# Fused cross-attention and FP4 FFN: two low halves of VectorE and two copies of ScalarE change places

## The chip, the cores and the metric

The kernel runs on one core of a Trainium2 chip. Its time is the device time of one execution in microseconds (us). A profile of one execution shows each engine: TensorE (PE, its weight loads as PEld), VectorE (DVE), ScalarE (ACT), GpSimd (POOL) and SyncE (SP, which issues the DMAs).

## The reference

The input x is 4 x 2048 rows of 512 numbers. A layer norm, a cross-attention with 16 heads of 32 numbers over 77 masked keys, and a residual add come first. Then follow a second layer norm and a feed-forward part of 1408 inner columns whose inputs and weights are rounded to FP4 in blocks of 16.

```
def fp4_quant_dequant(x):          # along the last dim, BLOCK = 16
    scale = jnp.maximum(jnp.max(jnp.abs(xb), axis=-1, keepdims=True) / 6.0, 1e-12)
    q = _GRID[jnp.searchsorted(_MID, jnp.abs(xb / scale))] * jnp.sign(xb) * scale
...
x = x + xattn(layernorm(x), ctx, ctx, mask, Wq, bq, Wk, bk, Wv, bv, Wo, bo)
xq = fp4_quant_dequant(layernorm(x))
h = silu(xq @ q(w_gate).T) * (xq @ q(w_up).T)
x = x + fp4_quant_dequant(h) @ q(w_down).T
```

## The kernel before

The 8192 rows are 64 tiles of 128 rows. Several tiles are in work at once. A step s does one stage of each of seven tiles, which the code calls e, d, f, a, b, n and m for the tiles s-2 to s+4. Tile m gets its first layer norm, n its scores and softmax, b its weighted values (o), a its projection, residual, second norm and quantized x (xq), f its gate and up products and h, d the quantized h, and e the down product and the result.

The order on each engine is written out by hand in a function `step` of that engine; nothing is reordered later. `tiles` calls it for s = 1 to 3, then in a loop for s = 4 to 59, then for s = 60: 60 steps. A prologue and an epilogue, with orders of their own, stand around them. An engine takes its instructions in this order, and semaphores (`wait_ge`) hold an instruction until what it reads is there and what it overwrites is free.

A matrix operand that needs more bits than one 16-bit number is kept as a high and a low half. ScalarE makes the high half by a copy, VectorE the low half from the whole and the high one, and one DMA transposes both. For three operands of the end of a step that is:

- o of tile b: `normalised` (L1628, VectorE) makes o_sb; `o_high` (L1201, ScalarE) copies it; `half_low(o_h, ...)` (L1406, VectorE) makes the low half; `o_transposed` issues the DMA.
- the quantized x of tile a: `rescale(xj)` (L1506, VectorE) makes xq; `xq_high` (L1222, ScalarE) copies it; `half_rest(xq_h, ...)` (L1411, VectorE) makes the low half; `xq_transposed` issues the DMA, which chunk 0 of the next step's gate and up product waits for.
- the quantized h of tile d: `h_high` (L1213, ScalarE), then `half_rest(h_h, ...)` (L1411, VectorE), then `h_transposed`.

SyncE issues in each step, among others, the probabilities' first half, then xq, o, h and the probabilities' second half, in this order and in one queue.

The gate and up product of tile f is made in four chunks of 352 columns (L851). After each, ScalarE takes the silu (`silu_chunk`, L1141) and VectorE multiplies it with the up part (`h_chunk`, L1648, the h product). Chunk 0 of a tile also waits for the h product of chunk 3 of the tile before, since they share PSUM banks. VectorE starts the next step with `first_norm` and `top(hj)` behind that product.

Of the kernel before, what the change touches and what calls it, by code (L numbers as in the profile page):

```python
# [34 lines left out]
def at_least(eng, sem, value):  # L35

    if not isinstance(value, int) or value > 0:
        eng.wait_ge(sem, value)
# [35 lines left out]
def xattn_fp4_ffn_kernel(nc, x, ctx, mask, wq, bq, wk, bk, wv, bv, wo, bo, w_gate, w_up, w_down, out):  # L74
# [40 lines left out]
    with ExitStack() as es:  # L115
# [47 lines left out]
        xq_h = halves[:, 2].bitcast(F16)  # L163
# [21 lines left out]
        xn2, xv, o_sb, _, xq = (q_room[:, n, :] for n in range(5))  # L185
# [867 lines left out]
        def _(act):  # L1053
# [84 lines left out]
            def silu_chunk(f, c):  # L1138
                act.wait_ge(gu_ps, f * CHUNKS + (c + 1))
                at_least(act, h_done, f * CHUNKS + (c - 1))  # L1140
                act.activation(silu_g[:, c % 2, :], gate_ps[c][:, 0:CW], ACT.Silu, scale=w_back[:, GATE_UP:GATE_UP + 1]).then_inc(silu_done, 1)  # L1141
# [9 lines left out]
            def exponentials_first(n):  # L1151
                at_least(act, p1_lo, n)
                at_least(act, p1_again, n)
                act.wait_ge(s_max, 2 * n + 1)
                exponentials(0, range(GROUPS))
# [5 lines left out]
            def probabilities_high(n, pair):  # L1161
                act.wait_ge(exp_done, 3 * n + pair + 2)
                at_least(act, pT_loaded[pair], 16 * n)
                act.copy(p_h[:, pair, HI].rearrange("p (h k) -> p h k", k=P)[:, :, 0:KEYS],  # L1164
                         probs[:, pair * PAIR:(pair + 1) * PAIR, 0:KEYS])\
                   .then_inc(p_hi[pair], 1)
# [7 lines left out]
            def q_high(n):  # L1174
                act.wait_ge(q_ps, n + 1)
                act.copy(qT[:, HI], four(q_bank)).then_inc(qT_hi, 1)  # L1176

            def masked(n):
                act.wait_ge(mask_loaded, 16 * n + 16)
                act.wait_ge(s_clear, GH * n + GH)  # L1180
                act.activation(score_ps, mask_raw[:].unsqueeze(1).unsqueeze(1).to_broadcast([P, GH, GROUPS, KEYS]),
                               ACT.Identity, bias=MASKED, scale=-MASKED).then_inc(mask_ready, 1)

            def normed(m):
                act.wait_ge(ln1_rstd, m + 1)
                at_least(act, xn_lo, m)
                act.activation(xn, x_in, ACT.Identity, bias=ln1_shift, scale=ln1_rstd_sb)\  # L1187
                   .then_inc(xn_ready, 1)

            def normed_high(m):  # L1190
                act.wait_ge(xn_ready, m + 1)
                at_least(act, xnT_loaded, 16 * m)
                act.copy(xn_h[:, HI], xn).then_inc(xn_hi, 1)

            def h_codes(d):
                code(h_code[:], hv, h_val, d + 1, h_coded)
# [22 lines left out]
            def xq_high(a):  # L1219
                act.wait_ge(xq_ready, a + 1)  # L1220
                at_least(act, xqT_loaded, 16 * a)
                act.activation(xq_h[:, HI], xq, ACT.Copy, scale=1.0 / SPLIT).then_inc(xq_hi, 1)  # L1222

            def step(e, d, f, a, b, n, m):
                if n is not None:
                    q_high(n)
                    masked(n)
                if m is not None:
                    normed(m)
                    normed_high(m)  # L1230
                if d is not None:
                    h_codes(d)
                if f is not None:
                    silu_chunk(f, 0)
                if n is not None:
                    exponentials_first(n)
                    exponentials_second(n, range(2))
                    probabilities_high(n, 0)
                    exponentials_second(n, range(2, GROUPS))
                    probabilities_again(n, 0)  # L1240
                if a is not None:
                    normed_second(a)
                if f is not None:
                    silu_chunk(f, 1)
                if a is not None:
                    x_codes(a)
                if n is not None:
                    probabilities_high(n, 1)
                if b is not None:
                    o_high(b)  # L1250
                if f is not None:
                    silu_chunk(f, 2)
                if a is not None:
                    xq_high(a)
                if n is not None:
                    probabilities_again(n, 1)
                if d is not None:
                    h_high(d)
                if f is not None:
                    silu_chunk(f, 3)  # L1260
# [140 lines left out]
        def _(dve):  # L1401
# [236 lines left out]
            def half_rest(dst, whole, high_done, low_done, tile):  # L1638

                dve.wait_ge(high_done, tile + 1)  # L1640
                rest(dst[:, LO], whole, dst[:, HI], low_done, tile + 1)

            def h_chunk(f, c):

                if c == 0:
                    at_least(dve, h_val, f)
                dve.wait_ge(silu_done, f * CHUNKS + (c + 1))
                own.did(dve.tensor_tensor(h[:, c * CW:(c + 1) * CW], up_ps[c][:, 0:CW], silu_g[:, c % 2, :], ALU.mult),  # L1648
                        h_done, f * CHUNKS + (c + 1))
# [8 lines left out]
            def probabilities_low(n, pair):  # L1658
                dve.wait_ge(p_hi[pair], n + 1)
                high, whole = (p_h[:, pair, HI].rearrange("p (h k) -> p h k", k=P)[:, :, 0:LOW_AT],  # L1660
                               probs[:, pair * PAIR:(pair + 1) * PAIR, :])
                low(p_h[:, pair].rearrange("p s (h k) -> p h s k", k=P)[:, :, :, LOW_AT:STACK],
                    whole.rearrange("p h (s k) -> p h s k", s=2), high.rearrange("p h (s k) -> p h s k", s=2),
                    p_lo[pair], n + 1)
# [23 lines left out]
            def step(e, d, f, a, b, n, m):  # L1688
                if d is not None:
                    hj = h_job(d)  # L1690
                if a is not None:
                    xj = x_job(a)
                if m is not None:
                    first_norm(m)
                if d is not None:
                    top(hj)
                if m is not None:
                    first_norm_end(m)
                if d is not None:
                    scale_h(hj)  # L1700
                    row_top(hj, d)
                    row_inverse(hj, d)
                if n is not None:
                    q_low(n)
                if d is not None:
                    divide(hj)
                if m is not None:
                    half_low(xn_h, xn, xn_hi, xn_lo, m)
                if n is not None:
                    maximum(n, 0)  # L1710
                    maximum(n, 1)
                if a is not None:
                    residual(a)
                    second_norm(a)
                    second_norm_end(a)
                if f is not None:
                    h_chunk(f, 0)
                if d is not None:
                    snap(hj)
                    rescale_h(hj, d)  # L1720
                if n is not None:
                    probabilities_low(n, 0)
                if e is not None:
                    tile_out(e)
                if a is not None:
                    top(xj)
                    scale(xj)
                    inverse(xj)
                    divide(xj)
                if f is not None:  # L1730
                    h_chunk(f, 1)
                if b is not None:
                    sums_inverse(b)
                    normalised(b)
                if a is not None:
                    snap(xj)
                    rescale(xj)
                if n is not None:
                    probabilities_low(n, 1)
                if b is not None:  # L1740
                    half_low(o_h, o_sb, o_hi, o_lo, b)
                if f is not None:
                    h_chunk(f, 2)
                if a is not None:
                    half_rest(xq_h, xq, xq_hi, xq_lo, a)
                if d is not None:
                    half_rest(h_h, hq, h_hi, h_lo, d)
                if f is not None:
                    h_chunk(f, 3)
                own.restart()  # L1750
# [232 lines left out]
```

## Time and profile before

| | us |
|---|---|
| median of 3 runs | 1689.78 (1688.87 to 1690.37) |
| the profiled execution | 1687.9 |
| its span in the profile | 1686.1 |
| VectorE busy | 1488.0 (88%) |
| TensorE busy, matmuls | 1458.9 (87%) |
| ScalarE busy | 1263.8 (75%) |
| GpSimd busy | 393.8 (23%) |

The span is the time from the first to the last recorded instruction. Times within it count from its start. "Busy" is the time in which an engine executes; what an engine waits for is in other views.

### The profile page before, as it was taken

The numbers are of one execution on the slowest core, as the hardware profiler recorded it, in microseconds if no ns is written. First come the engines' busy times: TensorE is split into PE (matmuls) and PEld (weight loads), VectorE is DVE, ScalarE is ACT, GpSimd is POOL, SyncE is SP. The second block draws the span as 40 slices with busy tenths as digits, with TensorE's granted clock in tenths as the row PEclk, the third lists the DMA queues.
The fourth block names the chain that finished last, engine by engine and source line by source line (L and its number), as shares of the span: only waits on it lengthen the run. The fifth ranks groups of instructions, "written<-read, shape, count | busy, mean of one in ns | idle before, by whom it ended". The sixth has DMA issues, their size and how long they took to land.

```text
span 1686.1 us, 43867 instructions
## 1 busy us (share of the span) xinstructions
PE 1458.9 (87%) x15235; PEld 936.0 (56%) x15300; DVE 1488.0 (88%) x2436; ACT 1263.8 (75%) x2415; POOL 393.8 (23%) x635
## 2 busy tenths in 40 slices
PE   3655799999999999999999999999999999999686
PEld 3343455665556555566555666556665566655443
DVE  5799699999999999999999999999999999999775
ACT  4666677788777887778877788777787777887531
POOL 5232222222222222222222122221212212122120
PEclk7876899999999999999999999999999999999999
DMA  7545687777786777777777767787777777677624
GB/s 250 198 127 121 120 167 167 160 162 176 165 179 160 162 173 172 168 158 160 174 178 172 157 160 167 173 173 156 166 169 177 173 159 161 161 178 163 141 74 95
DMA packets 718018, 272.71 MB, mean 162 GB/s; under 512 B 667578, under 2 KB 669526, under 8 KB 717982
## 3 DMA queue, kind: packets, MB, share of 16 engines
q1 hardware_dynamic: 716814, 272.06, 70.3%
q10 hardware_dynamic: 1168, 0.20, 0.1%
q8 instruction: 19, 0.31, 0.1%
q14 instruction: 17, 0.14, 0.0%
HBM read 73.75 MB, written 34.86 MB: 64 GB/s over the span
## 4 chain that ended last, share of the span: by engine, by line
DVE 37%; ACT 33%; issue 18%; DMA 4%; PE 3%; another core or an unknown queue 1%; DVEq 1%; ACTq 1%; SPq 1%; POOL 0%; POOLq 0%
ACT probs L1147 12%; DVE h_room L1495 7%; DVE h_sc L1459 6%; ACT h_room L1213 5%; ACT p_h L1170 5%; ACT L1147 5%; DVE h_room L1648 4%; ACT silu_g L1141 3%; DVE h_sc L1491 3%; ACT q_room L1205 3%; DVE x_sc L1459 3%; DVE q_room L1628 3%; DVE ln_stats L1612 2%; PE psum L777 2%
## 5 line engine op out<-in xcount | busy, mean ns | idle before, releaser
L851 PE MATMUL psum<-wguT,t_room 128*128 128x352 f16 x4096 | 647.5, 314 | 94.5 <-DMA t_room<-halves 78.5
L851 PEld LDWEIGHTS psum<-wguT,t_room 128*128 128x128 f16 x4096 | 392.5, 98 | 318.5 <-issue 86.7
L777 PE MATMUL psum<-wdT,ph_room 128*128 128x512 f16 x1408 | 317.6, 382 | 8.5 <-DMA ph_room<-h_room 4.3
L1147 ACT ACTIVATE probs<-psum,neg_max 128x77 f32<-128x77 f32 x1024 | 234.8, 350 | 4.9 <-DVE neg_max L1654 4.2
L777 PEld LDWEIGHTS psum<-wdT,ph_room 128*128 128x128 f16 x1408 | 138.3, 98 | 177.4 <-issue 9.4
L686 POOL TENSOR_TENSOR io_room<-io_room,bo_all 128x512 f32<-128x512 f32 x64 | 82.6, 1290 | 595.9 <-DVE h_room L1648 568.7
L777 PE MATMUL psum<-t_room,wqT 128*128 128x128 bf16 x3072 | 198.4, 221 | 0.0
L777 PEld LDWEIGHTS psum<-t_room,wqT 128*128 128x128 bf16 x3072 | 187.8, 99 | 3.0
L777 PE MATMUL psum<-woT,t_room 128*128 128x512 bf16 x704 | 166.5, 386 | 12.2 <-issue 10.1
L1141 ACT ACTIVATE silu_g<-psum,w_back 128x352 f32<-128x352 f32 x256 | 139.7, 546 | 21.6 <-PE psum L851 20.7
L1065 ACT ACTIVATE h_code<-h_room 128x1408 f16<-128x1408 bf16 (+2 forms) x94 | 107.6, 1151 | 62.1 <-DVE h_room L1495 62.1
L1187 ACT ACTIVATE io_room<-io_room,ln_shift,ln_rstd 128x512 f32<-128x512 f32 x64 | 52.2, 815 | 128.7 <-POOL ln_shift L676 128.7
L1648 DVE TENSOR_TENSOR h_room<-psum,silu_g 128x352 f32<-128x352 f32 x256 | 132.9, 519 | 12.8 <-ACT silu_g L1141 12.6
L1411 DVE SCALAR_TENSOR_TENSOR h_room<-h_room 128x1408 f16<-128x1408 f16 x64 | 104.0, 1625 | 26.0 <-ACT h_room L1213 26.0
L676 POOL TENSOR_SCALAR ln_shift<-ln_mean_var,ln_rstd 128x1 f32<-128x1 f32 x128 | 117.6, 919 | 12.6
L777 PEld LDWEIGHTS psum<-woT,t_room 128*128 128x128 bf16 x768 | 71.0, 99 | 85.2 <-issue 6.3
L672 POOL TENSOR_TENSOR ln_var_eps<-ln_mean_var,eps 128x1 f32<-128x1 f32 x128 | 25.0, 196 | 395.7 <-DVE ln_mean_var L1678 338.3
L1406 DVE TENSOR_TENSOR p_h<-probs,p_h 128x624 bf16<-128x624 f32 x128 | 103.9, 812 | 15.2 <-ACT p_h L1164 15.1
L1506 DVE TENSOR_TENSOR h_room<-h_code,h_sc 128x1408 f32<-128x1408 f16 x64 | 104.0, 1625 | 6.8 <-DVE h_code L1502 0.5
L1176 ACT CAST t_room<-psum 128x512 bf16<-128x512 f32 x64 | 37.5, 586 | 89.2 <-PE psum L777 89.2
L1495 DVE SCALAR_TENSOR_TENSOR h_room<-h_room,h_sc 128x1408 f32<-128x1408 f32 x64 | 103.2, 1612 | 0.1
L1459 DVE TENSOR_REDUCE h_sc<-h_room 128x88 f32<-128x1408 f32 x64 | 102.6, 1603 | 0.1
(135 smaller groups left out, 2295.8 us busy)
## 6 DMA issues: line engine op xcount, KB each, us to landing
io_room<-in_x_dram SPq DMA_DIRECT2D x128, 256.0 KB, 2.9
x_scratch<-x_new SPq DMA_DIRECT2D x64, 256.0 KB, 2.1
x_cur<-x_scratch SPq DMA_DIRECT2D x64, 256.0 KB, 2.7
out_dram<-io_room SPq DMA_DIRECT2D x64, 256.0 KB, 2.0
t_room<-halves SPq DMA_TRANSPOSE x192, 3.4
raw<-in_L_ffn_w_down_dram SPq DMA_DIRECT2D x4, 704.0 KB, 6.8
raw<-in_L_ffn_w_gate_dram SPq DMA_DIRECT2D x11, 256.0 KB, 2.6
raw<-in_L_ffn_w_up_dram SPq DMA_DIRECT2D x11, 256.0 KB, 2.9
```

The lines of the kernel that those rows point to most:

```text
L676: own.did(pool.tensor_scalar(shift, mean_var[:, 0:1], rstd, -1.0, ALU.mult, ALU.mult), done, value)
L777: ins = pe.matmul(dst, left(i), right(j), start=first and n == 0, stop=last and n == len(terms) - 1)
L851: ins = pe.matmul(ps[:, 0:CW], left[:, i, kc, :], wguT[:, which, j, kc, cols], start=(kc == 0 and i == HI), stop=(kc == KC - 1 and i == LO))
L1065: act.activation(dst, truncated(val), ACT.Copy, scale=CODE_SCALE).then_inc(done, 1)
L1141: act.activation(silu_g[:, c % 2, :], gate_ps[c][:, 0:CW], ACT.Silu, scale=w_back[:, GATE_UP:GATE_UP + 1]).then_inc(silu_done, 1)
L1147: ins = act.activation(probs[:, h, 0:KEYS], score_ps[:, r, g, :], ACT.Exp, bias=neg_max[:, h:h + 1])
L1406: return own.did(dve.tensor_tensor(dst, ps, high, ALU.subtract), signal, value)
L1411: return own.did(dve.scalar_tensor_tensor(dst, high, 1.0 - SPLIT, whole, ALU.mult, ALU.add), signal, value)
L1459: step_of(job, dve.tensor_reduce(job.sc[:, 0, 0:job.nb], blocks(job.src), AX_X, ALU.max, apply_absolute_value=True))
L1495: step_of(job, dve.scalar_tensor_tensor(blocks(job.val), blocks(job.src), job.gain * TIES_DOWN, spread(job.sc, 2, job.nb), ALU.mult, ALU.m ...
L1506: step_of(job, dve.tensor_tensor(blocks(job.res), blocks(job.code), spread(job.sc, row, job.nb), ALU.mult), job.done)
L1648: own.did(dve.tensor_tensor(h[:, c * CW:(c + 1) * CW], up_ps[c][:, 0:CW], silu_g[:, c % 2, :], ALU.mult), h_done, f * CHUNKS + (c + 1))
```

## The change

On ScalarE, within `step`, the copy of the quantized x (`xq_high`) moves ahead of the third silu, and the copy of o (`o_high`) behind it. On VectorE, the low half of the quantized x moves ahead of the third h product and the low half of o behind it. No instruction is added, removed or changed in size. The prologue, the epilogue and the other three engines' programs stay as they are.

```
@@ ScalarE, step @@
                 if n is not None:
                     probabilities_high(n, 1)
+                if a is not None:
+                    xq_high(a)
+                if f is not None:
+                    silu_chunk(f, 2)
                 if b is not None:
                     o_high(b)
-                if f is not None:
-                    silu_chunk(f, 2)
-                if a is not None:
-                    xq_high(a)
                 if n is not None:
                     probabilities_again(n, 1)
@@ VectorE, step @@
                 if n is not None:
                     probabilities_low(n, 1)
+                if a is not None:
+                    half_rest(xq_h, xq, xq_hi, xq_lo, a)
+                if f is not None:
+                    h_chunk(f, 2)
                 if b is not None:
                     half_low(o_h, o_sb, o_hi, o_lo, b)
-                if f is not None:
-                    h_chunk(f, 2)
-                if a is not None:
-                    half_rest(xq_h, xq, xq_hi, xq_lo, a)
                 if d is not None:
                     half_rest(h_h, hq, h_hi, h_lo, d)
```

On ScalarE the rows around the change in step 3, with what each waits for, read as follows. `halves<-q_room` at L1201 is the copy of o and at L1222 that of the quantized x; L1170 is `probabilities_again`, L1213 `h_high`.

```order
 L1065 ACTIVATE x_code<-q_room 128x512 [waits xq_val]
 L1164 CAST p_h<-probs 128x8x77 [waits pT1_loaded,exp_done]
-L1201 CAST halves<-q_room 128x512 [waits oT_loaded,o_ready]
-L1141 ACTIVATE silu_g<-psum,w_back 128x352 [waits h_done,gu_ps]
-L1222 ACTIVATE halves<-q_room 128x512 [waits xqT_loaded,xq_ready]
+L1222 ACTIVATE halves<-q_room 128x512 [waits xqT_loaded,xq_ready]
+L1141 ACTIVATE silu_g<-psum,w_back 128x352 [waits h_done,gu_ps]
+L1201 CAST halves<-q_room 128x512 [waits oT_loaded,o_ready]
 L1170 CAST p_h<-probs 128x8x77
 L1213 ACTIVATE h_room<-h_room 128x1408 [waits h_ready,hT_loaded]
```

The first of the three now waits for `xq_ready` instead of `o_ready`; everything behind it in the queue stands behind that wait.

On VectorE the same place of the step reads so. L1506 is `rescale(xj)`, which signals `xq_ready`; `halves` at L1406 is the low half of o, at L1411 that of the quantized x; `h_room<-h_room` at L1411 is the low half of h.

```order
 L1506 TENSOR_TENSOR q_room<-x_code,x_sc 128x512 [waits dve_step]
 L1406 TENSOR_TENSOR p_h<-probs,p_h 128x8x2x39 [waits p1_hi]
-L1406 TENSOR_TENSOR halves<-q_room,halves 128x512 [waits o_hi]
-L1648 TENSOR_TENSOR h_room<-psum,silu_g 128x352 [waits silu_done]
-L1411 SCALAR_TENSOR_TENSOR halves<-halves,q_room 128x512 [waits xq_hi]
+L1411 SCALAR_TENSOR_TENSOR halves<-halves,q_room 128x512 [waits xq_hi]
+L1648 TENSOR_TENSOR h_room<-psum,silu_g 128x352 [waits silu_done]
+L1406 TENSOR_TENSOR halves<-q_room,halves 128x512 [waits o_hi]
 L1411 SCALAR_TENSOR_TENSOR h_room<-h_room 128x1408 [waits h_hi]
 L1648 TENSOR_TENSOR h_room<-psum,silu_g 128x352 [waits silu_done]
```

The two low halves have changed places around the third h product; the low half of h and the fourth h product stay behind them.

## Rows read from the trace of the kernel before

**Rows 1.** The page, parts 1 and 4: busy time, and the chain by engine.
```profile
PE 1458.9 (87%) x15235; PEld 936.0 (56%) x15300; DVE 1488.0 (88%) x2436; ACT 1263.8 (75%) x2415; POOL 393.8 (23%) x635
...
DVE 37%; ACT 33%; issue 18%; DMA 4%; PE 3%; another core or an unknown queue 1%; DVEq 1%; ACTq 1%; SPq 1%; POOL 0%; POOLq 0%
```

**Rows 2.** The chain of waits, 817 to 823: start us, us, what.
```profile
817.98 0.70 ACT p_h L1170
818.68 1.28 ACT h_room L1213
...
821.52 0.52 DVE h_room L1648
```

**Rows 3.** Who waited for whom, 300 to 1500: total, times, longest.
```profile
PE psum L851 <- DMA t_room<-halves: 67.0, 51, 1.7
DVE x_sc L1459 <- ACT q_room L1205: 36.7, 52, 0.7
...
DVE h_room L1411 <- ACT h_room L1213: 17.1, 52, 0.3
...
ACT halves L1201 <- DVE q_room L1628: 8.9, 52, 0.2
```

**Rows 4.** ScalarE's timeline, 815 to 820: start us, us, instruction, idle before.
```profile
815.62 0.69 ACT L1164 CAST p_h<-probs 128x616 bf16<-128x616 f32 x1
816.49 0.62 ACT L1201 CAST halves<-q_room 128x512 bf16<-128x512 f32 x1 [0.17 <-DVE q_room L1628]
817.01 0.55 ACT L1141 ACTIVATE silu_g<-psum,w_back 128x352 f32<-128x352 f32 x1
817.46 0.62 ACT L1222 ACTIVATE halves<-q_room 128x512 f16<-128x512 f32 x1
817.98 0.70 ACT L1170 CAST p_h<-probs 128x616 bf16<-128x616 f32 x1
818.57 1.38 ACT L1213 ACTIVATE h_room<-h_room 128x1408 f16<-128x1408 f32 x1
```

**Rows 5.** VectorE's timeline, 815 to 822.
```profile
815.68 0.69 DVE L1628 TENSOR_TENSOR q_room<-psum,inv_sum 128x512 f32<-128x512 f32 x1
...
816.61 0.69 DVE L1506 TENSOR_TENSOR q_room<-x_code,x_sc 128x512 f32<-128x512 f16 x1
817.22 0.81 DVE L1406 TENSOR_TENSOR p_h<-probs,p_h 128x624 bf16<-128x624 f32 x1
817.94 0.69 DVE L1406 TENSOR_TENSOR halves<-q_room,halves 128x512 bf16<-128x512 f32 x1
818.54 0.52 DVE L1648 TENSOR_TENSOR h_room<-psum,silu_g 128x352 f32<-128x352 f32 x1
818.97 0.68 DVE L1411 SCALAR_TENSOR_TENSOR halves<-halves,q_room 128x512 f16<-128x512 f16 x1
819.98 1.63 DVE L1411 SCALAR_TENSOR_TENSOR h_room<-h_room 128x1408 f16<-128x1408 f16 x1 [0.33 <-ACT h_room L1213]
```

**Rows 6.** TensorE's timeline, 803 to 827, around the waits of a step.
```profile
803.60 2.54 PE L777 MATMUL psum<-woT,t_room 128*128 128x512 bf16 x11 [0.16 <-issue]
...
821.71 0.31 PE L881 MATMUL psum<-zeros_b 32*128 32x308 bf16 x4
823.34 2.56 PE L851 MATMUL psum<-wguT,t_room 128*128 128x352 f16 x16 [1.32 <-DMA t_room<-halves]
826.18 0.61 PE L892 MATMUL psum<-k_cur,t_room 32*128 32x77 bf16 x48 [0.28 <-DVE t_room L1406]
```

**Rows 7.** SyncE's timeline, 816 to 822: the issue of the transposes of xq and o.
```profile
819.88 2.66 SPq L405 DMA_TRANSPOSE t_room<-halves  x2
```

**Rows 8.** ScalarE's copies of xq in 300 to 1500: duration min/median/max in ns, first and last start.
```profile
L1222 ACT ACTIVATE halves<-q_room x52: 617/619/620, 303.8 to 1494.5; 128x512 f16<-128x512 f32 x52
```

**Rows 9.** Busy time by stretch: us, PE, PEld, DVE, ACT, POOL busy, PE clock, DMA.
```profile
799.21:822.56 23.35, 21.59 (x233) 13.85 (x234) 21.54 (x35) 18.79 (x37) 5.30 (x10) 1.00 0.75 166
```

**Rows 10.** TensorE's timeline, 188 to 212: a chunk of the gate and up product.
```profile
201.74 4.11 PE L851 MATMUL psum<-wguT,t_room 128*128 128x352 f16 x16 [5.94 <-DVE h_room L1648]
```

## The prediction

> **What bounds the kernel now.** I read the page first, then the chain of waits, then the table of who waited for whom, and then the timelines of one step in the middle. The page has three engines near each other: VectorE 88%, TensorE 87%, ScalarE 75% [rows 1]. Shares alone don't say whose time counts. The chain by engine does: VectorE 37% and ScalarE 33% of the span, with 18% "issue" between them, and TensorE 3% [rows 1]. So the end is set by a loop of hand-overs between VectorE and ScalarE, and TensorE, though busy, runs beside it. The steps are regular: 52 copies of xq start from 303.8 to 1494.5, that is 1190.7 / 51 = 23.35 us for a step [rows 8].
>
> Where the change lies, the reader should look at the chain in 817 to 823 [rows 2]: it runs through ScalarE's second copy of the probabilities (L1170, from 817.98), then through its copy of h (L1213, to 819.96), and only then is on VectorE, where the low half of h and the fourth h product follow. The table of waits says the same from the other side: VectorE waits in each of 52 steps for that copy of h, 17.1 us in all, or 0.33 each [rows 3, 5]. A copy of h that is late by any amount is thus late on the path, and VectorE has no cover left in front of it.
>
> **The change on ScalarE.** Nothing is added or removed; what moves is a wait. Before, ScalarE ends the high half of the probabilities at 815.62 + 0.69 = 816.31 and waits 0.17 us for o, which VectorE ends at 815.68 + 0.69 = 816.37; the copy of o starts at 816.49, so the hand-over takes 0.12 [rows 4, 5]. Afterwards the copy of xq is first in that place. Its source is ready when rescale(xj) ends, at 816.61 + 0.69 = 817.30 [rows 5], and nothing in front of that on VectorE is touched. With the same hand-over the copy of xq starts at 817.42. Before it started at 817.46 [rows 4]: it gains almost nothing by its new place, for it was never held up by what stood ahead of it by more than 0.04 us. What changes is that the silu and the copy of o, which used to fill the time until xq was ready, now stand behind it.
>
> The rest of the queue keeps its starts relative to one another. Copy of o to silu is 0.52, silu to copy of xq 0.45, copy of xq to the probabilities again 0.52, and from there to the copy of h 0.59: 2.08 us from 816.49 to 818.57 [rows 4]. The two copies are equally long (0.62 each), so their exchange leaves the 2.08 as it is. The copy of h starts at 817.42 + 2.08 = 819.50 instead of 818.57: **0.93 us late**. The same number comes out as the distance of the two sources, 817.30 - 816.37.
>
> **The change on VectorE.** The low half of xq waits for its copy, which ends at 817.42 + 0.62 = 818.04, just as VectorE is done with the probabilities' low half (817.22 + 0.81 = 818.03) [rows 5]: no new wait worth a name. It ends near 818.75 instead of 819.65. The third h product needs the third silu: 817.42 + 0.52 + 0.55 = 818.49, in time. The low half of o needs the copy of o, from 818.39 to 819.01, in time as well, and ends near 819.85. Three operations of the same lengths in another order (0.69, 0.52, 0.68) end within 0.2 us of where they ended. Then VectorE waits for the copy of h: its start at 819.98 moves by the 0.93, so that the wait of 0.33 grows to about 1.1 to 1.25. Behind it are queued the fourth h product, first_norm and top(hj), which begins the chain of the next step.
>
> **What it gives on the other side.** The low half of xq is ready 0.9 us sooner, and with it the transpose that chunk 0 waits for. TensorE waits there 67.0 / 51 = 1.31 us in a step [rows 3], from 822.02 to 823.34 [rows 6]. The issue was at 819.88, 0.23 behind the end of the low half at 819.65 [rows 5, 7], and the data was there 3.46 later; issued at about 819.0 it is there at 822.5. But chunk 0 also needs the fourth h product, which ended at 821.52 + 0.52 = 822.04 [rows 2] and now ends at 822.97. With a hand-over like those above TensorE starts near 823.1, 0.2 sooner by the clock of this step and 1.1 sooner beside VectorE. Nothing on the path uses that. Already before, the scores behind chunk 0 waited 0.28 for VectorE's low half of q [rows 6]; that wait becomes about 0.28 + 0.93 + 0.2 = 1.4, and from the scores on TensorE stands to VectorE as before. The transposes behind xq in SyncE's queue: o's low half ends at 819.85 where the queue before went past xq at 819.65 and later, so o is there about when it was; h and the second half of the probabilities follow their own producer and move with the chain by 0.93. GpSimd waits for the fourth h product and moves likewise.
>
> **The sum.** 0.93 us in each of 60 steps is 55.8 us, with no term against it. At the loop's end the delay stays, for the last h transpose and the probabilities' transpose behind it are held by the same low half of h. The profiled execution took 1687.9 us (span 1686.1), which is 1.9 below the median of 1689.8; so 1743.7 for an execution like it, a span of 1742, and 1745.6 by the median. The step becomes 24.28 us, and VectorE's share 1488 / 1742 = 85%.
>
> One size is not in the trace: the hand-over to the copy of xq in its new place. From below it is 0, which makes the step's loss 817.30 - 816.49 = 0.81 and the whole 48.6. From above I take 0.33, the length of the wait nearest to it on this chain, VectorE's for the copy of h [rows 3], in place of 0.12: 1.14 a step, 68. I take 0.12, since it is the same kind of copy behind the same kind of producer. That gives 1738 to 1758.
>
> **The rivals.**
>
> - *TensorE is the bound and the change frees it (faster).* For it: 87% busy, and 1.31 us of waiting for exactly the transpose that comes sooner. Chunk 0 would start at 822.5 instead of 823.34, held no more by the data but by the h product; 60 x 0.84 = 50 us less, 1639. Against it: TensorE has 3% of the chain, and the scores behind chunk 0 waited for VectorE in every step looked at. It decides only if chunk 0 has less slack than the 0.28 that these rows show. Chance 3%.
> - *ScalarE's spare time takes the wait (no change).* ScalarE is busy 18.79 of 23.35 us in a step [rows 9], so 0.93 more of waiting fits into it 4 times over. The time would stay at 1690. It holds only if the copy of h has 0.93 us of slack in front of VectorE; the 0.33 that VectorE waits for it in 52 of 52 steps [rows 3] says it has none, and so most of the loss must come through. Chance 4%. The Trainium skill (Perfetto Trace Analysis, Identifying the Most-Contended Engine) names the engine with the highest occupancy as the one whose work to improve first; taken alone that would be VectorE here, and a wait on the third busiest engine would be free. Here the trace speaks against reading it so.
> - *The clock of TensorE falls (slower still).* The granted clock is 1.00 (2.4 GHz) in a step with waits of 1.32 and 0.28 [rows 6, 9]; after a wait of 5.94 a chunk took 4.11 us instead of 2.56 [rows 10]. The new waits are about 1.1 and 1.4 in a step, each shorter than that by far, but together 1 us more than now. If chunk 0 and the projection ran in that ratio (4.11 / 2.56 = 1.6), (2.56 + 2.54) x 0.6 = 3.1 us more, less the 1.4 of slack, up to 1.7 a step would come on top: 60 x 2.6 = 158, 1848. It decides from a stretch of more than 1.4 us on. Chance 3%. The Trainium skill (TensorE: Matmul & The Clock Gate, A second HAM failure mode: psum-queue depth-cycling) has a kernel whose short and frequent idle times between groups of matmuls make the clock go down and up; by that rule this rival would be likelier.
> - *The loss is smaller or larger than the bounds*: 20 to 48 us, because part of ScalarE's queue closes up faster than it did, 5%; 68 to 90, because the sequencer's own steps for the thresholds in front of the third silu now come behind the wait, 5%.
>
> **How the numbers follow.** The likeliest case, a loss of 48 to 68 us, has 80%: 1738 to 1758, and 1745.6 is its number. The five others have 20%. A measurement of this kernel tells about 0.2% (3.4 us) from no change. Faster 0.03, the same 0.04, slower 0.93.
>
> **What the changed profile would show.** ScalarE's copy of xq starts about 0.8 us later behind the high half of the probabilities than o's copy did, with a wait of about 1.1 for q_room L1506 in place of 0.17 for L1628, and 8.9 us in the table becomes some 55. VectorE's wait for the copy of h grows from 0.33 to 1.1 or 1.25, the largest growth of any wait of VectorE. Chunk 0 no longer waits for the transpose but for h_room L1648, and the scores wait 1.4 for the low half of q. The granted clock stays at 1.00. I am wrong if the copy of h starts as early behind o as before (2.08 us), if VectorE's wait for it stays near 0.33, or if steps stay at 23.35 us.

## The result and the profile after

| | before | after |
|---|---|---|
| median, 4 runs each | 1689.74 us (1688.87 to 1690.37) | 1743.99 us (1742.94 to 1744.58) |
| ratio, 95% interval | | 1.0321 (1.0303 to 1.0339) |
| the profiled execution | 1687.9 us | 1742.9 us |
| its span | 1686.1 us | 1741.1 us |

The changed kernel is 3.2% slower, by 54.3 us of the medians. The page of its profile, parts 1 and 4, has the engines about as busy as before in microseconds, in a longer span (compare [rows 1]):

```profile
PE 1473.7 (85%) x15300; PEld 938.0 (54%) x15300; DVE 1493.9 (86%) x2436; ACT 1262.8 (73%) x2415; POOL 393.3 (23%) x635
...
DVE 39%; ACT 32%; issue 17%; DMA 4%; PE 3%; ACTq 1%; another core or an unknown queue 1%; DVEq 1%; SPq 1%; POOL 0%; POOLq 0%
```

No work was added: VectorE has 5.9 us more, ScalarE 1.0 less, and TensorE's 14.8 more come with 65 matmul records that the trace before does not have (15300 to 15235). So nearly all of the 55 us of span is waiting. Where it is stands in the table of who waited for whom, 300 to 1500, of the changed kernel (total, times, longest; compare [rows 3]):

```profile
PE psum L892 <- DVE t_room L1406: 74.4, 49, 1.5
...
ACT halves L1222 <- DVE q_room L1506: 55.2, 50, 1.1
DVE h_room L1411 <- ACT h_room L1213: 54.3, 49, 1.1
PE psum L851 <- DVE h_room L1648: 48.5, 49, 1.0
...
DVE x_sc L1459 <- ACT q_room L1205: 35.1, 50, 0.7
```

Read the pairs. ScalarE's short wait for o (8.9 us) is gone, and its wait for the quantized x has come (55.2, or 1.10 a step). VectorE's wait for the copy of h went from 17.1 to 54.3, 0.33 to 1.11 a step; its wait for the second norm stayed at 0.7. TensorE no longer waits for the transpose but for the fourth h product, and then longer for VectorE's low half of q.

ScalarE's timeline of the changed kernel, 815 to 822 (compare [rows 4]):

```profile
816.27 0.69 ACT L1164 CAST p_h<-probs 128x616 bf16<-128x616 f32 x1
818.07 0.63 ACT L1222 ACTIVATE halves<-q_room 128x512 f16<-128x512 f32 x1 [1.10 <-DVE q_room L1506]
818.61 0.54 ACT L1141 ACTIVATE silu_g<-psum,w_back 128x352 f32<-128x352 f32 x1
819.04 0.61 ACT L1201 CAST halves<-q_room 128x512 bf16<-128x512 f32 x1
819.55 0.71 ACT L1170 CAST p_h<-probs 128x616 bf16<-128x616 f32 x1
820.16 1.38 ACT L1213 ACTIVATE h_room<-h_room 128x1408 f16<-128x1408 f32 x1
```

VectorE's timeline of the changed kernel, 817 to 824 (compare [rows 5]):

```profile
817.26 0.69 DVE L1506 TENSOR_TENSOR q_room<-x_code,x_sc 128x512 f32<-128x512 f16 x1
817.87 0.81 DVE L1406 TENSOR_TENSOR p_h<-probs,p_h 128x624 bf16<-128x624 f32 x1
818.73 0.69 DVE L1411 SCALAR_TENSOR_TENSOR halves<-halves,q_room 128x512 f16<-128x512 f16 x1
819.34 0.52 DVE L1648 TENSOR_TENSOR h_room<-psum,silu_g 128x352 f32<-128x352 f32 x1
819.78 0.68 DVE L1406 TENSOR_TENSOR halves<-q_room,halves 128x512 bf16<-128x512 f32 x1
821.57 1.62 DVE L1411 SCALAR_TENSOR_TENSOR h_room<-h_room 128x1408 f16<-128x1408 f16 x1 [1.11 <-ACT h_room L1213]
823.11 0.52 DVE L1648 TENSOR_TENSOR h_room<-psum,silu_g 128x352 f32<-128x352 f32 x1
```

The start of rescale(xj) makes a common zero for the two kernels, since nothing ahead of it changed: 816.61 before, 817.26 after. From there the copy of xq starts after 0.85 before and 0.81 now, so it gained 0.04 us by its new place. The copy of h starts after 1.96 before and 2.90 now, 0.94 late, and the low half of h after 3.37 and 4.31, the same 0.94 late. All of ScalarE's lateness is handed on to VectorE. (The third h product and the two low halves end 0.16 us later than before, so the wait itself grew by only 0.78, from 0.33 to 1.11.)

TensorE's timeline of the changed kernel, 822 to 828 (compare [rows 6]):

```profile
823.68 2.56 PE L851 MATMUL psum<-wguT,t_room 128*128 128x352 f16 x16 [0.99 <-DVE h_room L1648]
...
827.76 0.61 PE L892 MATMUL psum<-k_cur,t_room 32*128 32x77 bf16 x48 [1.52 <-DVE t_room L1406]
```

Chunk 0 starts 6.42 us behind rescale(xj) where it took 6.73 before, and all it gains, and the step's lengthening with it, is waited away in front of the scores. The clock stayed where it was. A stretch of the changed kernel, with PE clock as the third number from the end (compare [rows 9]):

```profile
600.00:900.00 300.00, 267.95 (x2889) 171.28 (x2886) 267.50 (x421) 230.64 (x441) 66.09 (x112) 1.00 0.71 161
```

The copies of h of the changed kernel start from 310.7 to 1499.4, 50 of them: 1188.7 / 49 = 24.26 us a step, 0.91 more than 23.35. Times 60 steps that is 54.6 of the 55.0 us of span.

### The profile page after: what moved, and what is told of

Read it like the earlier page. It is cut to its first block, busy times and chain, and to the rows that moved or that the text cites. A ratio compares the mean times of both kernels' runs of the same rounds, so it can differ in the third digit from the quotient of the medians.

```text
span 1741.1 us, 43932 instructions
## 1 busy us (share of the span) xinstructions
PE 1473.7 (85%) x15300; PEld 938.0 (54%) x15300; DVE 1493.9 (86%) x2436; ACT 1262.8 (73%) x2415; POOL 393.3 (23%) x635
## 4 chain that ended last, share of the span: by engine, by line
DVE 39%; ACT 32%; issue 17%; DMA 4%; PE 3%; ACTq 1%; another core or an unknown queue 1%; DVEq 1%; SPq 1%; POOL 0%; POOLq 0%
ACT probs L1147 11%; DVE h_room L1495 7%; DVE h_sc L1459 5%; ACT h_room L1213 5%; ACT L1147 4%; ACT silu_g L1141 4%; DVE h_room L1648 4%; DVE h_sc L1491 3%; ACT q_room L1205 3%; DVE x_sc L1459 3%; DVE q_room L1506 2%; DVE q_room L1628 2%; ACT p_h L1170 2%; DVE ln_stats L1612 2%; ACT halves L1201 2%
## 5 line engine op out<-in xcount | busy, mean ns | idle before, releaser
L777 PE MATMUL psum<-wdT,ph_room 128*128 128x512 f16 x1408 | 317.7, 382 | 6.9 <-DMA ph_room<-h_room 4.2
L777 PEld LDWEIGHTS psum<-wdT,ph_room 128*128 128x128 f16 x1408 | 138.4, 98 | 175.7 <-issue 9.2
L777 PE MATMUL psum<-t_room,wqT 128*128 128x128 bf16 x3072 | 198.4, 221 | 0.0
L777 PEld LDWEIGHTS psum<-t_room,wqT 128*128 128x128 bf16 x3072 | 187.8, 99 | 3.0
L777 PE MATMUL psum<-woT,t_room 128*128 128x512 bf16 x768 | 181.5, 387 | 1.4 <-DMA t_room<-halves 1.4
L1411 DVE SCALAR_TENSOR_TENSOR h_room<-h_room 128x1408 f16<-128x1408 f16 x64 | 103.9, 1624 | 71.3 <-ACT h_room L1213 71.3
L676 POOL TENSOR_SCALAR ln_shift<-ln_mean_var,ln_rstd 128x1 f32<-128x1 f32 x128 | 121.2, 947 | 12.6
L892 PE MATMUL psum<-k_cur,t_room 32*128 32x77 bf16 x3072 | 40.1, 197 | 92.0 <-DVE t_room L1406 88.9
L1406 DVE TENSOR_TENSOR p_h<-probs,p_h 128x624 bf16<-128x624 f32 x128 | 104.0, 812 | 15.2 <-ACT p_h L1164 15.1
L777 PEld LDWEIGHTS psum<-woT,t_room 128*128 128x128 bf16 x768 | 71.1, 99 | 84.9 <-issue 6.2
L1506 DVE TENSOR_TENSOR h_room<-h_code,h_sc 128x1408 f32<-128x1408 f16 x64 | 104.0, 1625 | 6.8 <-DVE h_code L1502 0.5
```

Source lines behind the costliest of these rows:

```text
L676: own.did(pool.tensor_scalar(shift, mean_var[:, 0:1], rstd, -1.0, ALU.mult, ALU.mult), done, value)
L777: ins = pe.matmul(dst, left(i), right(j), start=first and n == 0, stop=last and n == len(terms) - 1)
L1406: return own.did(dve.tensor_tensor(dst, ps, high, ALU.subtract), signal, value)
L1411: return own.did(dve.scalar_tensor_tensor(dst, high, 1.0 - SPLIT, whole, ALU.mult, ALU.add), signal, value)
L1506: step_of(job, dve.tensor_tensor(blocks(job.res), blocks(job.code), spread(job.sc, row, job.nb), ALU.mult), job.done)
```

## The experiments

Times are medians, each beside runs of the kernel before on the same chip; the ratio to it has its 95% interval. Steps are worked out like the 24.26 above, from the first and last start of the copies of h in 300 to 1500. Three explanations were at stake. A: the loss is the copy of h, held in ScalarE's queue behind the wait for the quantized x. B: the order on VectorE costs, because the low half of o comes later. C: TensorE's wait for the transpose is worth time, and the loss hides the gain.

**ScalarE's part alone.** VectorE as before.

```
                     probabilities_high(n, 1)
+                if a is not None:
+                    xq_high(a)
+                if f is not None:
+                    silu_chunk(f, 2)
                 if b is not None:
                     o_high(b)
-                if f is not None:
-                    silu_chunk(f, 2)
-                if a is not None:
-                    xq_high(a)
```

> Only ScalarE's part of the change; VectorE keeps its old order. Theory A (the loss is the copy of h, held in ScalarE's queue behind the wait for the quantized x): the copy of h is 0.93 us late a step as in the whole change, VectorE's low half of o has to wait for its later copy but ends its three operations near 820.8, just ahead of the end of the copy of h at 820.9; so the whole loss, 54 to 60 us, about 1744 to 1750. Rival B (the order on VectorE costs, because the low half of o and its transpose come later): most of the loss is gone, under 1710.

1756.18 us, ratio 1.0398 (1.038 to 1.0415): 67.7 us over before. The loss is all there, so B falls as its cause. The copy of h starts 2.90 us behind rescale(xj) and the low half of h 4.31, as in the changed kernel. But the loss is 8 to 14 us more than expected, and the step is 24.51 us on average, not 24.26. The table of who waited for whom of this kernel, 300 to 1500:

```profile
PE psum L851 <- DMA t_room<-halves: 105.6, 49, 2.8
ACT halves L1222 <- DVE q_room L1506: 54.1, 49, 1.1
DVE halves L1406 <- ACT halves L1201: 49.3, 49, 1.0
...
DVE x_new L1670 <- PE psum L777: 20.4, 17, 1.4
```

VectorE's wait has moved from the copy of h to the copy of o, as this order makes it. So this run does not tell which of the late copies costs; the runs that move only the copy of h do. New is the last row, a wait for the projection in 17 of 49 steps. TensorE's timeline of this kernel shows why: in 364 to 394, two steps in a row, and then the longest chunk 0 of 300 to 1500:

```profile
364.03 2.56 PE L851 MATMUL psum<-wguT,t_room 128*128 128x352 f16 x16 [2.43 <-DMA t_room<-halves]
...
367.46 2.54 PE L777 MATMUL psum<-woT,t_room 128*128 128x512 bf16 x11 [0.16 <-issue]
...
388.28 3.77 PE L851 MATMUL psum<-wguT,t_room 128*128 128x352 f16 x16 [2.41 <-DMA t_room<-halves]
...
393.12 2.54 PE L777 MATMUL psum<-woT,t_room 128*128 128x512 bf16 x11 [0.16 <-issue]
...
878.35 4.87 PE L851 MATMUL psum<-wguT,t_room 128*128 128x352 f16 x16 [2.76 <-DMA t_room<-halves]
```

The low half of xq is late here, and TensorE waits 1.6 to 2.8 us for its transpose, 2.16 on average. In 16 of the 49 steps chunk 0, behind that wait, takes 3.77 to 4.87 us instead of 2.56: it ran partly or wholly at the lower of the clock's two levels (1.2 of 2.4 GHz). The projection (L777) starts 4.84 us behind the start of chunk 0 in the second of the two steps, against 3.43 in the first, and comes too late for VectorE. The granted clock is 0.98 in 300:400, where the other kernels have 1.00, and 0.50 in the stretch of that longest chunk. Between copies of h, the 16 steps with such a chunk take 24.8 to 25.0 us, one of them 26.5, and all others 24.27 or 24.28. Where the clock stays up, ScalarE's part alone costs what the whole change costs.

```profile
300.00:400.00 100.00, 89.37 (x940) 56.64 (x943) 88.20 (x137) 78.00 (x156) 22.77 (x37) 0.98 0.72 162
...
878.35:883.30 4.95, 4.95 (x28) 2.39 (x32) 4.24 (x8) 2.64 (x3) 1.35 (x4) 0.50 0.99 211
```

The Trainium skill (TensorE: Matmul & The Clock Gate, HAM oscillation — how this bites in real kernels) has a kernel that waits 3 to 5 us for a DMA in each round and starts every round at the lower clock. This trace agrees in part: the clock fell in 16 of 49 steps, each time behind a shorter wait than those, of 2.34 to 2.76 us, and in 17 others it stayed up behind waits of 2.26 to 2.64.

**VectorE's part alone.** ScalarE as before.

```
                     probabilities_low(n, 1)
+                if a is not None:
+                    half_rest(xq_h, xq, xq_hi, xq_lo, a)
+                if f is not None:
+                    h_chunk(f, 2)
                 if b is not None:
                     half_low(o_h, o_sb, o_hi, o_lo, b)
-                if f is not None:
-                    h_chunk(f, 2)
-                if a is not None:
-                    half_rest(xq_h, xq, xq_hi, xq_lo, a)
```

> Only VectorE's part; ScalarE keeps its old order. Theory A: the low half of the quantized x follows its copy (end 818.08) with at most 0.1 us of wait, the three operations end near 819.9, before the copy of h at 819.95, so no loss: within 3 us of 1690, with TensorE's chunk 0 starting 0.5 to 0.9 us earlier for nothing. Rival B: a loss of 20 to 56 us here. Rival C (TensorE's wait for the transpose of the quantized x is on the path, its gain being hidden in the whole change by ScalarE's loss): 20 to 50 us faster.

1688.91 us against 1688.5, ratio 0.9999 (0.9989 to 1.0008) over 10 and 13 runs. The same table of this kernel:

```profile
PE psum L892 <- DVE t_room L1406: 57.2, 51, 1.3
...
PE psum L851 <- DMA t_room<-halves: 23.6, 51, 1.1
...
DVE h_room L1411 <- ACT h_room L1213: 0.5, 3, 0.2
```

TensorE's wait for the transpose fell from 1.31 to 0.46 us a step, and its wait for the low half of q rose to 1.12, where a step of before has 0.28 [rows 6]. The 0.85 us were given back one product later. B and C both fall for this kernel: the part neither costs nor brings anything.

The last row is a warning about the table. VectorE's wait for the copy of h has all but gone from it (17.1 us before), and yet nothing was gained. VectorE's timeline of this kernel:

```profile
818.55 0.69 DVE L1506 TENSOR_TENSOR q_room<-x_code,x_sc 128x512 f32<-128x512 f16 x1
...
821.09 0.68 DVE L1406 TENSOR_TENSOR halves<-q_room,halves 128x512 bf16<-128x512 f32 x1
821.92 1.63 DVE L1411 SCALAR_TENSOR_TENSOR h_room<-h_room 128x1408 f16<-128x1408 f16 x1
```

The low half of h still starts 3.37 us behind rescale(xj), as before, for it is the copy of h that sets it. VectorE still waits on the way there, but in pieces too short to be listed, one of them of 0.15 in front of the low half of h (821.77 to 821.92).

**Half a dose.** ScalarE's copy of the quantized x stands ahead of the silu, but behind the copy of o; VectorE as before.

```
                 if b is not None:
                     o_high(b)
+                if a is not None:
+                    xq_high(a)
                 if f is not None:
                     silu_chunk(f, 2)
-                if a is not None:
-                    xq_high(a)
```

> Half a dose: on ScalarE the copy of the quantized x moves ahead of the third silu, but the copy of o stays ahead of both; VectorE as before. Theory A: the copy of the quantized x starts at 817.42 where the silu started at 817.01, so the copy of h is 0.41 us late: 60 x 0.41 = 25 us, about 1714 (1708 to 1720). If what counts is only that the copy of the quantized x stands ahead of the third silu (the silu itself late), the whole 0.93 or nothing would show.

1714.44 us (1707.86 to 1717.4), ratio 1.0145 (1.0115 to 1.0174), that is 26 us, as expected. The table has ScalarE's wait for the quantized x at 0.31 a step and VectorE's for the copy of h at 0.74, 0.41 more than before:

```profile
DVE h_room L1411 <- ACT h_room L1213: 37.6, 51, 0.7
...
ACT halves L1222 <- DVE q_room L1506: 16.0, 51, 0.3
```

The copy of h starts 2.38 us behind rescale(xj), 0.42 later than before. The loss goes with the microseconds by which the copy of h is late, not with the order as such.

**The wait kept, the copy of h taken out from behind part of it.** The changed kernel, with this on ScalarE:

```
+                if d is not None:
+                    h_high(d)
                 if n is not None:
                     probabilities_again(n, 1)
-                if d is not None:
-                    h_high(d)
```

> The changed kernel, with ScalarE's copy of h moved ahead of its second copy of the probabilities. The wait for the quantized x stays at about 1.1 us. Theory A: the copy of h starts 1.49 behind the copy of the quantized x instead of 2.09, that is 0.34 later than in the kernel before instead of 0.93: 20 us over the kernel before, about 1710 (1704 to 1716). Rival (the wait itself costs whatever stands behind it): no change against the changed kernel, 1744.

1705.33 us, ratio 1.0102 (1.0085 to 1.0119): 39 us less than the changed kernel's 1744. The table of this kernel:

```profile
ACT halves L1222 <- DVE q_room L1506: 56.3, 51, 1.1
...
DVE h_room L1411 <- ACT h_room L1213: 25.6, 51, 0.5
```

ScalarE waits for the quantized x as long as ever, 1.10 us, and 16.8 of the 54 us are left. The copy of h starts 2.29 us behind rescale(xj), 0.33 later than in the kernel before (0.34 was expected), and the step is 23.65 us, 0.31 more. A wait costs the delay of what another engine needs from behind it.

**The source sooner.** The changed kernel, with the quantized x made ahead of o on VectorE:

```
+                if a is not None:
+                    snap(xj)
+                    rescale(xj)
                 if b is not None:
                     sums_inverse(b)
                     normalised(b)
-                if a is not None:
-                    snap(xj)
-                    rescale(xj)
```

> The changed kernel, with the two operations that make the quantized x (snap and rescale) ahead of the two that make o on VectorE. The quantized x is ready near 816.8 instead of 817.3. Theory A: the wait on ScalarE shrinks by about 0.6 us to 0.5, the copy of h is about 0.35 late against the kernel before: 1705 to 1716. Rival E (the order of the copies as such costs, not what they wait for): 1744 as in the changed kernel.

1713.35 us (1708.27 to 1714.8), ratio 1.0151 (1.0134 to 1.0168). The same order of copies as in the changed kernel costs 25 us instead of 54 (the profiled execution, the fastest of the four, took 1708.27), with its wait at 0.57 a step and a new one of 0.26 on VectorE for the code of x:

```profile
ACT halves L1222 <- DVE q_room L1506: 29.0, 51, 0.6
...
DVE x_code L1502 <- ACT x_code L1065: 13.3, 51, 0.3
```

**The other way round.** If a late copy of h costs, a sooner one should bring VectorE's 0.33 us. The kernel before, with the edit on `h_high` and `probabilities_again` shown above:

> The kernel before, with ScalarE's copy of h ahead of its second copy of the probabilities. Theory A: the copy of h ends 0.6 us sooner, near 819.36, and VectorE, done at 819.65, no longer waits its 0.33: 60 x 0.33 = 20 us faster, about 1670 (1666 to 1676). Rival D (that wait of VectorE is not what sets the step; something else is late just behind it, such as the probabilities' second transpose, which now waits for the later copy): no change, 1690.

1665.7 us, ratio 0.9863 (0.9846 to 0.9879), 22.7 us faster. VectorE's wait for the copy of h is gone from the table, and the step is 1191.9 / 52 = 22.92 us, 0.43 less than before. That is more than the 0.33 that was expected, and the time lies 0.3 us below the range. VectorE's timeline of this kernel has the difference:

```profile
806.88 0.69 DVE L1506 TENSOR_TENSOR q_room<-x_code,x_sc 128x512 f32<-128x512 f16 x1
...
809.25 0.68 DVE L1411 SCALAR_TENSOR_TENSOR halves<-halves,q_room 128x512 f16<-128x512 f16 x1
809.84 1.62 DVE L1411 SCALAR_TENSOR_TENSOR h_room<-h_room 128x1408 f16<-128x1408 f16 x1
```

The low half of h starts 2.96 us behind rescale(xj) instead of 3.37, which is 0.41 sooner. Without a wait between them, it starts at 809.84, while the row ahead of it ends at 809.25 + 0.68 = 809.93. So a listed wait of 0.33, counted from the end of the row ahead, hides about 0.08 more.

**More room.** The same, with two more moves. The one on ScalarE lets the second norm come sooner, for which VectorE waits 0.71 us a step; the one on VectorE gives the second silu, which would then be late, more time. The two were not run apart.

```
@@ ScalarE @@
                     exponentials_second(n, range(2, GROUPS))
-                    probabilities_again(n, 0)
                 if a is not None:
                     normed_second(a)
+                if n is not None:
+                    probabilities_again(n, 0)
@@ VectorE @@
-                if f is not None:
-                    h_chunk(f, 1)
                 if b is not None:
                     sums_inverse(b)
                     normalised(b)
+                if f is not None:
+                    h_chunk(f, 1)
```

> A version meant to beat both: the kernel before, with ScalarE's copy of h ahead of its second copy of the probabilities, ScalarE's second norm ahead of the probabilities' first second copy, and VectorE's second h product behind the two operations on o. Theory A: besides the 0.33 us, VectorE's wait of 0.71 for the second norm shrinks by 0.6, of which the second silu (bound to its table load) leaves perhaps 0.3 to 0.4: 0.6 to 0.75 a step, 36 to 45 us faster, 1645 to 1654. If the second silu gives all of it back: 1670.

1628.5 us, ratio 0.9643 (0.9626 to 0.9659): 60 us faster than the kernel before and 115 faster than the changed one. TensorE's wait for the transpose and all that the table has left of VectorE's waits, 300 to 1500, in 54 steps:

```profile
PE psum L851 <- DMA t_room<-halves: 35.5, 54, 1.2
...
DVE x_new L1671 <- PE psum L777: 7.3, 33, 0.7
DVE p_h L1407 <- ACT p_h L1164: 6.5, 34, 0.2
DVE x_sc L1460 <- ACT q_room L1205: 0.8, 3, 0.3
```

The expectation of 36 to 45 us was missed, as it had the second silu, behind its table load, hold VectorE again. It did not: the h product that needs it now stands behind the two operations on o. The wait for the second norm fell from 36.7 to 0.8 us in the table. The step is 1184.1 / 53 = 22.34 us, 1.01 less than before and 0.58 less than with the copy of h moved alone.

**Is the transpose worth anything now?** Here TensorE's wait for it is followed at once by the scores. Three kernels on one chip: the last one again, the last one with VectorE's low half of the quantized x directly behind that of o, and the last one with VectorE's part of the studied change (its diff is shown above).

```
                 if b is not None:
                     half_low(o_h, o_sb, o_hi, o_lo, b)
+                if a is not None:
+                    half_rest(xq_h, xq, xq_hi, xq_lo, a)
                 if f is not None:
                     h_chunk(f, 2)
-                if a is not None:
-                    half_rest(xq_h, xq, xq_hi, xq_lo, a)
```

> The version with more room once more, on the same chip as the two others, for comparison with them: 1626 to 1631.

> The version with more room (1628.5 us), in which VectorE no longer waits for ScalarE and TensorE's 1.07 us of waiting for the transpose of the quantized x is followed at once by the scores: the low half of the quantized x stands ahead of the third h product, the low half of o ahead of both. It ends 0.4 us sooner, and its copy is ready (815.15) before VectorE reaches it (815.50). If TensorE's side has come onto the path (VectorE waits 7.3 us in 33 steps for the projection), up to 0.14 us a step comes back: 1620 to 1627. If VectorE alone sets the step: 1628.

> The version with more room, with VectorE's part of the studied change: the low half of the quantized x first. Its copy ends at 815.15, where VectorE would start at 814.90, so it waits some 0.3 us a step: 60 x 0.3 = 18 us against, with up to 8 us back from the earlier transpose: 1634 to 1646. If, as in the kernel before, that part has no effect: 1628.

1628.18, 1627.51 and 1645.75 us; to the kernel before 0.9641 (0.962 to 0.9662), 0.9635 (0.9615 to 0.9656) and 0.9743 (0.9723 to 0.9762). A sooner transpose brings nothing that can be told from zero even here. It did come sooner, as the table of the second kernel shows:

```profile
PE psum L851 <- DMA t_room<-halves: 21.8, 54, 1.0
...
DVE p_h L1407 <- ACT p_h L1164: 11.0, 52, 0.2
...
DVE x_new L1671 <- PE psum L777: 0.8, 2, 0.5
```

TensorE waits 21.8 us for it instead of 35.5, and VectorE's wait for the projection shrank from 7.3 to 0.8. But its wait for the probabilities' high half grew from 6.5 to 11.0.

VectorE's part of the change, free in the kernel before, costs 17.6 us here. The table of the third kernel has the reason, 0.22 us in each of 53 steps:

```profile
DVE halves L1412 <- ACT halves L1222: 11.6, 53, 0.4
```

The step is 1176.0 / 52 = 22.62 us, 0.28 longer, and the low half of h starts 0.31 later behind rescale(xj) than in the version with more room (3.27 against 2.96). The low half of xq starts later than VectorE is ready for it, and VectorE has no wait for the copy of h left behind it that would take this up.

## Why the prediction was right

- *The bound* (a loop of hand-overs between VectorE and ScalarE): right. Moving the copy of h by 0.94 later, by 0.42 later and so far forward that VectorE no longer waits for it moved the time by 54, 26 and -23 us, while TensorE's wait for the transpose could shrink by 0.85 a step for nothing.
- *The copy of h 0.93 us late*: 0.94 measured. The hand-over, the one size that the trace of before did not have, was 0.12 as taken (817.95 to 818.07), and the queue behind it kept its spacing: 2.09 for 2.08.
- *No new wait on VectorE*: right. The low half of xq started 0.05 behind the end of what stood ahead, and VectorE's wait for the copy of h is the only one of its listed waits that grew, to 1.11 (1.1 to 1.25 was said).
- *TensorE*: the order of events was right, the sizes were off by a little. Chunk 0's wait was 0.99 instead of 1.1, as the hand-over from the h product is 0.05 us (823.63 to 823.68), and the scores' wait 1.52 instead of 1.4. Neither is a term of the sum.
- *The sum*: 55.8 expected, 54.3 measured by the medians and 55.0 by the spans; 0.91 a step for 0.93. The forecast took all 60 steps alike, and the 49 between the copies of h that were measured are alike.
- *Faster through TensorE*: refuted by VectorE's part alone, 0.9999. *ScalarE's spare time takes the wait*: refuted by the result itself and by ScalarE's part alone; ScalarE is 73% busy in the changed kernel, and a wait put into it made the kernel 3.2% slower. The section of the Trainium skill that the prediction named (Perfetto Trace Analysis, Identifying the Most-Contended Engine) says whose work to improve first, and no run here takes work off an engine; as a rule for which engine may wait for free, the shares would have misled here.
- *The clock falls*: not in the changed kernel (1.00), though two waits a step, of 0.99 and 1.52, are what the prediction had counted in this rival's favour. But it was nearer than its 3%. With ScalarE's part alone TensorE's wait lay in one piece, of 2.16 us on average, and the clock fell in a third of the steps. There it cost 0.5 to 0.7 us in such a step, once 2.2, and not the 1.7 in every step that the prediction had put on it. VectorE's part, worth nothing by itself, is what differs between the two kernels, so it kept the clock up in the changed one. That it did so by splitting TensorE's wait in two fits the rows but was not tested.

What stays open: what decides in which steps of ScalarE's part alone the clock falls, as the waits before them (2.43 and 2.41) hardly differ.

## What to carry to other kernels

An instruction that is moved forward in an in-order queue gains nothing if its source is not ready; it carries its wait to the new place, and everything that used to fill that time stands behind it. Price such a move by how much later the new first instruction's source is ready than the old one's (here 817.30 - 816.37), and then look which instruction behind it another engine already waits for. The same look backwards finds the gain: of the operations in front of an instruction that another engine waits for, those that nobody awaits soon can go behind it (here 0.43 and 0.58 us a step, 3.6% of the kernel with three moves). And judge a step by when its instructions start, not by the list of waits: with VectorE's part alone a wait of 17.1 us left the list, and the time stayed.

## What the runs showed of the hardware

In the kernel with ScalarE's part alone TensorE waited 1.6 to 2.8 us once in each step of 24 us, and the granted clock fell in 16 of 49 steps, although TensorE was about 90% busy (1081.96 of 1200 us in 300 to 1500). A chunk then took 3.77 to 4.87 us instead of 2.56. All 16 stood behind a wait of 2.34 to 2.76 us, and 17 other chunks behind waits of 2.26 to 2.64 took 2.56. In the changed kernel two waits of 0.99 and 1.52 us with a product of 2.56 between them left it at 1.00.

From the end of one row to the start of the row that waited for it took 0.12 us from VectorE to ScalarE's copy (817.95 to 818.07), 0.05 from VectorE to TensorE (823.63 to 823.68), and 0.03 from ScalarE to VectorE's low half of h (821.54 to 821.57). An operation of VectorE that waited for nothing started 0.09 before the recorded end of the one ahead of it (809.84 and 809.93).
